# Shared expert first, routing weights turned at the tile's end, projection rows made by ScalarE

### Which function is being tuned?

```python
xn = layernorm(x)                                  # 8192 rows x 128
# state-space branch: a second norm, then a projection to 512 columns
xr = xn * rsqrt(mean(xn * xn) + 1e-6) * norm_w
x_branch, gate = split(xr @ W_in.T)
xc = silu(conv4(x_branch) + conv_b)
dt, Bp, Cp = soft_clamp(softplus(xc @ W_dt.T + b_dt)), xc @ W_B.T, xc @ W_C.T
# experts: 16 routed ones of 64 columns, two shared ones of 64
scores = sigmoid(xn @ router_weight.T)             # rows x 16
sc = scores + e_bias
group_scores = sum(top_k(sc by 4 groups of 4, 2))  # the best 2 groups stay
masked = where(group in top_k(group_scores, 2), sc, 0)
tidx = top_k(masked, 4)
tw = 2.5 * scores[tidx] / (sum(scores[tidx]) + 1e-20)
g = silu(sum_e tw_e * down_e(silu(gate_e(xn)) * up_e(xn)) + shared(xn))
x = x + s * g                                      # s: output of the scan
```

### Which lines change?

The shared pair becomes step 0, and routed experts are steps 1 to 8. The turn of the routing weights moves from after step 5 to between the gate product of step 8 and the down product of step 6, their copy behind the projection's copy; their store and loads move behind the stores of `dt`, `dtx` and `xc`. The norms move from step 5 to step 3, and VectorE makes only `xn`; ScalarE makes the projection's rows `xr` as `xn` times a factor of each row, and their turn moves ahead of step 6. The routing has 28 links instead of 35 and is spread over steps 1, 2, 4, 5 and 6. The diff, without the declarations:

```diff
...
@@ -267,18 +270,26 @@
                     load(k + 3, 1 - p)
                 if has_rows(kk):
                     store_diagonals(k - 1, 1)
+                if has_norms(kk):
+                    wait(xn_ok, xn_ok.at(k2))
+                    sp.dma_start(rows_of("xn", k2), xn[:]).then_inc(xn_st.sem, 16)
                 if has_routing(kk):
                     wait(G_ok, G_ok.at(k1))
                     sp.dma_start(rows_of("G", k1), G[:]).then_inc(G_st.sem, 16)
                 if has_rows(kk):
                     store_rows(k - 1)
+                if has_experts(kk):
+                    wait(dt_ok, dt_ok.at(k))
+                    sp.dma_start(rows_of("dt", k), dt[:]).then_inc(dt_st.sem, 16)
+                    wait(dtx_ok, dtx_ok.at(k))
+                    sp.dma_start(rows_of("dtx", k), dtx[:]).then_inc(dtx_st.sem, 16)
+                if has_routing(kk):
+                    wait(xc_ok, xc_ok.at(k1, 2))
+                    sp.dma_start(scratch["xc"][:, bass.ds(k1 * MT, MT)].rearrange("(c p) t -> p c t", p=P),
+                                 xc[:, 1 - p]).then_inc(xc_st.sem, 16)
                 if has_routing(kk):
                     wait(cT_ok, cT_ok.at(k1))
                     sp.dma_start(scratch["cs"][bass.ds(k1 * E_ALL, E_ALL), :], cT[:]).then_inc(c_st.sem, 16)
-                if has_norms(kk):
-                    wait(xn_ok, xn_ok.at(k2))
-                    sp.dma_start(rows_of("xn", k2), xn[:]).then_inc(xn_st.sem, 16)
-                if has_routing(kk):
                     wait(c_st, c_st.at(k1))
                     if has_rows(kk):
                         wait(hid_ok, hid_ok.at(k, 0))
@@ -289,15 +300,6 @@
                                              "(j h) t -> h j t", h=2)[h:h + 1].broadcast_to([64, 4, MT])).then_inc(
                                                  cb_ld[i].sems[1 - p], 16)
                 if has_experts(kk):
-                    wait(dt_ok, dt_ok.at(k))
-                    sp.dma_start(rows_of("dt", k), dt[:]).then_inc(dt_st.sem, 16)
-                    wait(dtx_ok, dtx_ok.at(k))
-                    sp.dma_start(rows_of("dtx", k), dtx[:]).then_inc(dtx_st.sem, 16)
-                if has_routing(kk):
-                    wait(xc_ok, xc_ok.at(k1, 2))
-                    sp.dma_start(scratch["xc"][:, bass.ds(k1 * MT, MT)].rearrange("(c p) t -> p c t", p=P),
-                                 xc[:, 1 - p]).then_inc(xc_st.sem, 16)
-                if has_experts(kk):
                     store_diagonals(k, 0)
 
             turns(sp, body)
@@ -320,12 +322,13 @@
 
             def weighted(k, p, j):
                 s = (p + j) % 2
-                if j % 4 == 0:
-                    pool.wait_ge(cb_ld[j // 4].sems[p], cb_ld[j // 4].at(k, p, 2))
+                e = j - 1
+                if e % 4 == 0:
+                    pool.wait_ge(cb_ld[e // 4].sems[p], cb_ld[e // 4].at(k, p, 2))
                     pool.sem_inc(spare, 1)
                 ready(down_ok, down_ok.at(k, j - 1))
                 pool.wait_ge(hb_ok.sem, hb_ok.at(k, j + 1))
-                pool.tensor_tensor(hid[:, s], hb[:, s], cb[:, p, j], ALU.mult).then_inc(hid_ok.sem, 1)
+                pool.tensor_tensor(hid[:, s], hb[:, s], cb[:, p, e], ALU.mult).then_inc(hid_ok.sem, 1)
 
             def roots(k):
                 step = [0]
@@ -339,13 +342,13 @@
 
                 ready(moments, moments.at(k))
                 link(pool.tensor_scalar(pt[:, 0], mv[:, :, 1], 1e-5, None, ALU.add))
-                link(pool.tensor_tensor(rstd[:, 0], pt[:, 0], mhalf[:], ALU.pow))
-                link(pool.tensor_tensor(pt[:, 1], rstd[:, 0], rstd[:, 0], ALU.mult))
+                link(pool.tensor_tensor(rstd[:], pt[:, 0], mhalf[:], ALU.pow))
+                link(pool.tensor_tensor(pt[:, 1], rstd[:], rstd[:], ALU.mult))
                 link(pool.tensor_tensor(pt[:, 2], pt[:, 1], mv[:, :, 1], ALU.mult))
                 link(pool.tensor_scalar(pt[:, 3], pt[:, 2], 1e-6, None, ALU.add))
-                link(pool.tensor_tensor(pt[:, 1], pt[:, 3], mhalf[:], ALU.pow))
-                link(pool.tensor_tensor(rstd[:, 1], pt[:, 1], rstd[:, 0], ALU.mult))
                 pool.sem_inc(rstd_ok.sem, 1)
+                ready(xr_ok, xr_ok.at(k, 0))
+                pool.tensor_tensor(rms[:], pt[:, 3], mhalf[:], ALU.pow).then_inc(rms_ok.sem, 1)
 
             def sum_taps(k, c, t):
 
@@ -359,16 +362,16 @@
                 if kk == -2:
                     roots(0)
                     return
-                for j in range(NJ - 1):
-                    if has_experts(kk):
+                for j in range(NJ):
+                    if has_experts(kk) and j >= 1:
                         weighted(k, p, j)
-                    if j == 1 and has_norms(kk):
+                    if j == 0 and has_norms(kk):
                         roots(k + 2)
                     if not has_routing(kk):
                         continue
                     if j == 0:
                         ready(xc_ok, xc_ok.at(k1, 0))
-                    for c, t in (((0, 1),), ((0, 2),), ((0, 3),), ((1, 1),), ((1, 2),), ((1, 3),), (), ())[j]:
+                    for c, t in (((0, 1),), ((0, 2),), ((0, 3),), ((1, 1),), ((1, 2),), ((1, 3),), (), (), ())[j]:
                         sum_taps(k1, c, t)
 
             turns(pool, body)
@@ -379,22 +382,25 @@
             tp_r.give(pe)
             pe.wait_ge(front_load, 16 * 3)
 
+            def w(j):
+                return (j - 1) % NJ
+
             def gate_up(k, p, j):
                 s = (p + j) % 2
                 pe.wait_ge(hb_ok.sem, hb_ok.at(k, j - 1))
-                pe.matmul(gu[:, s, 0], gate_w[:, j * P:(j + 1) * P], xnT[:, p], start=True, stop=True)
-                pe.matmul(gu[:, s, 1], up_w[:, j * P:(j + 1) * P], xnT[:, p], start=True,
+                pe.matmul(gu[:, s, 0], gate_w[:, w(j) * P:(w(j) + 1) * P], xnT[:, p], start=True, stop=True)
+                pe.matmul(gu[:, s, 1], up_w[:, w(j) * P:(w(j) + 1) * P], xnT[:, p], start=True,
                           stop=True).then_inc(gu_ok.sem, 1)
 
             def down(k, p, j):
                 s = (p + j) % 2
-                if j < NE:
-                    pe.wait_ge(hid_ok.sem, hid_ok.at(k, j + 1))
+                if j > 0:
+                    pe.wait_ge(hid_ok.sem, hid_ok.at(k, j))
                 else:
-                    pe.wait_ge(hb_ok.sem, hb_ok.at(k, NJ))
+                    pe.wait_ge(hb_ok.sem, hb_ok.at(k, 1))
                 if j == 0:
                     pe.wait_ge(g_ok.sem, g_ok.at(k, 0))
-                pe.matmul(py[:], down_w[:, j], hid[:, s], start=(j == 0), stop=(j == NJ - 1)).then_inc(down_ok.sem, 1)
+                pe.matmul(py[:], down_w[:, w(j)], hid[:, s], start=(j == 0), stop=(j == NJ - 1)).then_inc(down_ok.sem, 1)
 
             def logits_of(k, p):
                 pe.wait_ge(xnT_ok.sem, xnT_ok.at(k))
@@ -447,12 +453,13 @@
                 mm.then_inc(c_tp.sem, 1)
 
             def turn_xr(k):
-                pe.wait_ge(xn_ok.sem, xn_ok.at(k))
+                pe.wait_ge(xr_ok.sem, xr_ok.at(k))
                 for q in range(MQ):
                     mm = pe.transpose(one[:, q * P:(q + 1) * P], xr[:, q], ident[:])
                 mm.then_inc(tp_r.sem, 1)
 
             def turn_xn(k):
+                pe.wait_ge(xn_ok.sem, xn_ok.at(k))
                 for q in range(MQ):
                     mm = pe.transpose(one[:, q * P:(q + 1) * P], xn[:, q], ident[:])
                 mm.then_inc(tp_n.sem, 1)
@@ -501,17 +508,15 @@
                     if has_routing(kk):
                         pe.wait_ge(G_ok.sem, G_ok.at(k1))
                     turn_xc(k, p)
-                if has_routing(kk):
-                    pe.wait_ge(gr_ok.sem, gr_ok.at(k, 0))
-                    turn_c(k1)
+                if has_norms(kk):
+                    if has_routing(kk):
+                        pe.wait_ge(th_ok.sem, th_ok.at(k1))
+                    if has_rows(kk):
+                        pe.wait_ge(gr_ok.sem, gr_ok.at(k, 0))
+                    turn_xr(k2)
                 if has_experts(kk):
                     gate_up(k, p, 6)
                     down(k, p, 4)
-                if has_norms(kk):
-                    if has_routing(kk):
-                        pe.wait_ge(cT_ok.sem, cT_ok.at(k1))
-                    turn_xr(k2)
-                if has_experts(kk):
                     gate_up(k, p, 7)
                     down(k, p, 5)
                 if has_norms(kk):
@@ -524,8 +529,15 @@
                     project(k2)
                 if has_experts(kk):
                     gate_up(k, p, 8)
+                if has_routing(kk):
+                    if has_rows(kk):
+                        pe.wait_ge(gr_ok.sem, gr_ok.at(k, 0))
+                    turn_c(k1)
+                if has_experts(kk):
                     down(k, p, 6)
                 if has_norms(kk):
+                    if has_routing(kk):
+                        pe.wait_ge(cT_ok.sem, cT_ok.at(k1))
                     turn_xn(k2)
 
```

(125 more changed lines are left out.)

### Where does the old version spend its time?

The page is one execution under the profiler, slowest core; times in us unless marked ns, Lnnn a source line. Parts: engine busy times, 40 slices in busy tenths (PEclk is TensorE's granted clock), DMA queues, the critical chain, the costliest instruction groups (busy, mean ns, idle before and its releaser), DMA issues. The chain is left out here.

```text
span 1746.7 us, 32725 instructions
## 1 busy us (share of the span) xinstructions
PE 1466.3 (84%) x10128; PEld 899.8 (52%) x10128; DVE 1449.6 (83%) x2744; ACT 1177.8 (67%) x1917; POOL 1094.8 (63%) x724
## 2 busy tenths in 40 slices
PE   4988888888899895988898898989989847877766
PEld 2444444444444452555555555555655536666653
DVE  4778788888888873899889988999899939999967
ACT  3555555555555554889889878898898826666744
POOL 3555555555555553989898887989889744444300
PEclk9999999999989998699889869898788869999988
DMA  4566555555555567756555555565565342221003
GB/s 129 129 185 186 184 166 163 163 169 174 163 164 170 172 179 236 156 152 160 143 150 153 158 145 142 149 163 151 139 164 150 105 125 67 72 72 56 18 2 96
DMA packets 274965, 245.46 MB, mean 141 GB/s; under 512 B 22688, under 2 KB 244896, under 8 KB 274848
## 3 DMA queue, kind: packets, MB, share of 16 engines
q1 hardware_dynamic: 274848, 244.04, 49.9%
HBM read 159.54 MB, written 84.41 MB: 140 GB/s over the span
## 5 line engine op out<-in xcount | busy, mean ns | idle before, releaser
L1010 POOL TENSOR_TENSOR s_z<-s_a,s_dtb 128x1024 f32<-128x1024 f32 x256 | 597.1, 2369 | 8.3 <-DMA s_dtb<-dt 8.3
L1035 PE MATMUL s_U<-s_dtx,s_bd 32*128 32x256 f32 x2048 | 326.0, 445 | 60.6 <-DVE s_h L1199 42.4
L328 POOL TENSOR_TENSOR m_hid<-m_hb,m_cb 128x512 f32<-128x512 f32 x128 | 201.9, 1577 | 277.0 <-DVE m_hb L681 277.0
L1184 DVE TENSOR_TENSOR s_a<-s_h,s_dA 128x512 f32<-128x512 f32 x512 | 327.2, 680 | 11.8 <-ACT s_dA L1121 11.8
L1121 ACT ACTIVATE s_dA<-s_z 128x512 f32<-128x512 f32 x512 | 288.6, 596 | 57.9 <-DVE s_a L1184 56.0
L1199 DVE TENSOR_TENSOR s_h<-s_a,s_U 128x512 f32<-128x512 f32 x460 | 294.1, 680 | 4.0 <-PE s_U L1035 3.8
L1035 PEld LDWEIGHTS s_U<-s_dtx,s_bd 32*128 32x128 f32 x2048 | 202.2, 208 | 146.5 <-issue 62.6
L1113 ACT ACTIVATE s_z<-s_z 128x1024 f32<-128x1024 f32 x256 | 266.8, 1042 | 5.0 <-POOL s_z L1010 5.0
L550 ACT ACTIVATE m_sl<-m_gu 128x512 f32<-128x512 f32 x144 | 85.7, 595 | 225.0 <-PE m_gu L386 224.7
L1076 PE MATMUL s_Y<-s_h,s_cd 128*32 128x256 f32 x2048 | 162.6, 472 | 0.0
L385 PE MATMUL m_gu<-m_xnT,m_gate_w 128*128 128x512 f32 x288 | 161.6, 645 | 0.0
(11 more groups left out here) (180 smaller groups left out, 2590.7 us busy)
## 6 DMA issues: line engine op xcount, KB each, us to landing
m_cb<-cs SPq DMA_DIRECT2D x64, 512.0 KB, 8.6
bcd<-m_bcd SPq DMA_DIRECT2D x32, 1024.0 KB, 12.1
s_dtb<-dt SPq DMA_DIRECT2D x256, 128.0 KB, 2.9
s_dtx<-dtx SPq DMA_DIRECT2D x128, 128.0 KB, 3.0
s_bd<-bcd SPq DMA_DIRECT2D x128, 128.0 KB, 3.1
s_cd<-bcd SPq DMA_DIRECT2D x256, 64.0 KB, 2.7
G<-m_G SPq DMA_DIRECT2D x16, 512.0 KB, 3.0
xc<-m_xc SPq DMA_DIRECT2D x16, 512.0 KB, 11.2
```

Of the source, the lines that this page charges most:

```text
L328: pool.tensor_tensor(hid[:, s], hb[:, s], cb[:, p, j], ALU.mult).then_inc(hid_ok.sem, 1)
L1010: pool.tensor_tensor(z[:, t % ZR].rearrange("p (n d) -> p n d", n=4), a16[:], dtb[:, j % RING, t % 4].unsqueeze(1).broadcast_to([P, 4, DI] ...
L1035: mm = pe.matmul(U[:, t % 2, n // 2, n % 2 * DI:(n % 2 + 1) * DI], bd[r, s, q, n % 2 * P:(n % 2 + 1) * P], dtx[r, s, q], start=True, stop= ...
L1184: v.tensor_tensor(a[:, at], h[:, (t - 1) % HR, at], dA[:, at], ALU.mult).then_inc(v_ok.sem, 1)
```

### How fast was the old version?

| what | before |
|---|---|
| median of 3 runs | 1748.9 us (1741.02 to 1748.94) |
| profiled execution | 1748.5 us, span 1746.7 us |
| PE busy over the span | 1466.3 us (84%) |
| DVE busy | 1449.6 us (83%) |
| ACT busy | 1177.8 us (67%) |
| POOL busy | 1094.8 us (63%) |
| loads of the weights `m_cb<-cs` | 64 of 512 KB, 8.6 us from issue to landing |

### What was predicted before the run?

TensorE was taken as the engine nearest its limit, idling 5.07 us of a 41.1 us tile. Up to 6.0 us a tile removable, less 2.6 of new waits, leaves 3.4, times about 15 tiles 51 us: 1698 us, range 1676 to 1724.

### What happened to the run time?

Faster: a run takes 1.2% less time than it did.

The changed kernel takes 1724.2 us (median, 1721.28 to 1731.74), the kernel before, run beside it, 1746.3; the ratio is 0.988 with an interval of 0.984 to 0.9921, that is 14 to 28 us faster. The profiled executions have spans of 1719.5 and 1746.7 us.

The account below looks back on a forecast made before the run.

Parts of the forecast that it names:

- the first mechanism: Expert stage: moving the weights' turn to the tile's end and shortening the routing removes TensorE's wait, 9.8 us over three tiles.
- The 5.07 us that TensorE idles are the routing's and the rows' waits, so up to 6.0 us a tile can go: Expert stage: waits for routing weights, projection's rows and their copy explain all TensorE idling; removable 3.3 + 1.4 + 1.3 us.
- 4.7 us of old waits: Expert stage, per tile: the 3.3 and 1.4 us parts of the removable 6.0 us, without the 1.3 us of slowed products.
- About 2.6 us come back as new waits: Per tile, new waits for ScalarE's rows behind taps and halo, the last routing links, and the weights' copy: about 2.6 us.
- The last links behind the drive rows: Routing's end, behind the drive rows: expected as one of three new waits, together about 2.6 us a tile.
- The long wait costs a second time, 1.3 us a tile of half clock: Products behind TensorE's wait for the routing weights run slow, the gate product 1.91 us against 1.02; estimated 1.3 us a tile.
- The memory trip as the strongest way to a slower kernel: Weights' store and loads, begun at the tile's end, may hold the next tile's first weighted expert: 5 us a tile, 1775 us.

### Why was the prediction wrong?

The forecast was a gain of 51 us to 1698 us; measured are 1724.2 us, a gain of 22 us with an interval of 14 to 28. The direction and the first mechanism were right (TensorE's wait for the routing weights, 3.3 us a tile, is gone), the size was not.

**What made the kernel faster.** TensorE needs the drive rows (`dtx`), which VectorE makes, for the projection. Means over the same twelve steady tiles of each kernel, from the start of the SiLU of the tile's expert output to the end of the drive rows and from there to the next such SiLU; the ratio is to the kernel before as it ran beside each:

| kernel | to the drive rows | behind them | median us | ratio |
|---|---|---|---|---|
| before | 27.24 | 13.81 | 1746.3 | 1 |
| changed | 25.05 | 14.61 | 1724.2 | 0.988 |
| rows made by ScalarE, but early | 24.89 | 15.89 | 1741.7 | 0.9984 |
| rows made by VectorE again | 24.53 | 16.07 | 1738.8 | 0.995 |
| short routing alone | 25.66 | 15.35 | 1741.8 | 0.9977 |
| long routing in the changed kernel | 24.74 | 14.67 | 1729.1 | 0.99 |
| five links left out | 24.43 | 14.59 | 1712.8 | 0.9776 |
| five links left out, rows early | 23.50 | 14.55 | 1704.2 | 0.9757 |

The change brings the drive rows 2.19 us earlier and gives 0.80 back behind them, where TensorE now waits 0.76 us for the weights' copy. Ahead of the drive rows two things are gone: TensorE no longer stands 3.26 us a tile at the turn of the weights until VectorE has made its whole routing, and VectorE no longer makes the norms between the products of steps 5 and 6 (4.06 us in the kernel before, from 315.28 to 319.34). With the wait for the weights taken away by the short routing alone, the drive rows came 1.58 us earlier; how the 2.19 us divide between the two is not shown. That makes about 1.4 us a tile, 16.7 us over twelve steady tiles (492.6 less 475.9). The first tiles win 4.5 us more (the second such SiLU at 125.86 and not 130.35) and the last two lose 4.9 (62.8 us and not 57.9), together the 16.3 us by which the stage is shorter. In the last two tiles GpSimd waited 9.8 us for the weights' loads, and before for none; that this costs the 4.9 us is not shown by a run of its own.

**"The 5.07 us that TensorE idles are the routing's and the rows' waits, so up to 6.0 us a tile can go": this step failed.** The waits of an engine that works in order were added up as if each could be taken away by itself. Behind them stood another chain with hardly any slack, and its lines could be read before. From the timeline of the kernel before:

```profile
321.04 1.22 DVE L738 TENSOR_TENSOR m_dtx<-m_dt,m_pair 128x1024 f32<-128x1024 f32 x1
...
323.09 1.96 PE L409 MATMUL m_pair<-m_xrT,m_w_in 128*128 128x512 f32 x4 [0.41 <-ACT m_xrT L635]
```

The drive rows ended at 322.26 us, and TensorE was through with the work ahead of the projection at 322.68 (323.09 less its wait of 0.41): had TensorE alone come more than 0.42 us earlier, it would have waited for them.

The runs showed it from three sides. With the routing shortened alone in the kernel before, the wait for the weights vanished, TensorE stood 3.75 us a tile at the next turn, and the kernel took 1741.8 us. With ScalarE's rows made earlier in the changed kernel, the wait at their turn fell by 1.5 us a tile, that for the drive rows rose by 2.2, and it took 1741.7 us. Only with the rows early and five routing links between the products of steps 5 and 6 left out did both waits shrink, to a tile of 38.06 us and 1704.2 us.

In the terms of the sum: the forecast was 4.7 us of old waits less 2.6 of new ones, 2.1 us of idle time a tile, and 1.3 of half clock. Over the twelve steady tiles TensorE's idle time fell by 0.85 us a tile (4.64 to 3.79) and its busy time by 0.54 (36.41 to 35.87).

**"About 2.6 us come back as new waits": too small.** They were 3.78 us a tile. Two of the places that were named were there: ScalarE's rows behind taps and halo (1.94) and the weights' copy (0.76). The drive rows (0.49) and the width rows (0.59) weren't thought of. The last links behind the drive rows, also named, hold nothing in a steady tile: with seven more links there the kernel took 1729.1 us, against 1721.28 to 1731.74 of the changed one.

**"The long wait costs a second time, 1.3 us a tile of half clock": the term was laid on the wrong side.** Where TensorE waits for the drive rows anyway, the half clock ahead of them costs next to nothing. Two tiles of the changed kernel side by side, at a granted clock of 0.96 and of 1.00, took 40.09 and 40.10 us: what TensorE gains in the second it waits for the drive rows (1.2 us there, none in the first). In the kernel before it was the same: two tiles at 0.94 and 0.87 ahead of the drive rows (from 418.25 and 459.34 us) took 41.09 and 41.07 us, and the wait for the projection's rows, 1.53 us in the first, was gone in the second. So little of the 1.3 us was to be had, and the granted clock rose only from 0.95 to 0.97 in the steady stretch, since the wait of 1.93 us for the projection's rows is followed by half-clock products too. With five links left out TensorE waits for the drive rows in no steady tile, and there the half clock ahead of them does cost: of the nine tiles with a wait for the width rows, the five with half-clock products took 40.19 us in the mean, the four without 38.69.

Behind the drive rows it costs in full. With the projection's rows made early by ScalarE the drive rows come about as soon as in the changed kernel (24.89 and 25.05 us), but TensorE waits for them 2.70 us a tile, and the projection then takes 3.16 to 3.58 us in ten of twelve tiles and not 1.98. Two tiles of that kernel next to each other show the price: with the same stretch ahead (25.39 and 25.38 us) and nearly the same wait (2.75 and 2.66 us), the stretch behind was 16.08 us at a granted clock of 0.90 and 14.49 at 1.00. In the mean it is 1.28 us longer than in the changed kernel, the tile 1.12, and the stage ends 12.8 us later; the medians differ by 17.5, and where the other 4.7 us lie is not shown.

So the changed kernel owes much of its gain to luck: its rows come late, the wait for them stands ahead of the drive rows, where it costs little, and so keeps the wait right ahead of the projection short. When these rows came in time, made by VectorE at step 3 or earlier by ScalarE, the kernel took 1738.8 and 1741.7 us. The forecast did not see this.

**The memory trip as the strongest way to a slower kernel** was feared at 5 us a tile. In twelve steady tiles GpSimd waited for the loads twice, 2.0 us in all; in the last two, which are shorter, 9.8 us.

### What carries over to other kernels?

Before the waits of an engine are added up as a gain, look for the next event that holds the same engine, and ask how long after the present one it comes: a wait can shrink only by that slack. A shorter chain helps little where another wait stands right behind it. An independent chain, like the routing here, is best not put on its engine ahead of work that gates another engine: five links left out there were worth 37.5 us in one order and 11.4 in another; moving them behind was not tried. Making one operand earlier can cost time, if the engine then runs into one long wait just ahead of work that nothing hides: the projection's rows made earlier took 17.5 us from a gain of 22.

### What did the runs show of the hardware?

Small VectorE instructions with two inputs are stretched beside GpSimd. In the changed kernel (timeline, one tile):

```profile
345.36 1.26 POOL L357 TENSOR_TENSOR m_acc<-m_acc,m_tap 128x512 f32<-128x512 f32 x1
...
345.52 1.18 DVE L814 TENSOR_TENSOR m_r_sel<-m_r_cum,m_r_eq 128x64 f32<-128x64 f32 x1
346.74 0.22 DVE L815 TENSOR_TENSOR m_r_sel<-m_r_sel,m_r_le 128x64 f32<-128x64 f32 x1
...
352.12 6.62 POOL L331 TENSOR_TENSOR m_hid<-m_hb,m_cb 128x512 f32<-128x512 f32 x2 [2.09 <-DVE m_hb L703]
```

The first selection product ended 0.08 us after GpSimd's add and took 1.18 us; the next one, of the same shape, took 0.22 with GpSimd idle. So the cost of a routing link depends on what GpSimd does just then. It goes the other way too: in this tile two of GpSimd's weightings beside VectorE's diagonals took 6.62 us together, where one took 1.27 a few steps earlier. The Trainium skill, "SBUF — State Buffer", section "Who interferes with whom", says that a VectorE instruction with two SBUF inputs contends with a GpSimd instruction that reads SBUF, and that the two engines' shared ports are a lock held for the whole instruction; the trace agrees, with 1.18 us against 0.22.

It is not two inputs alone: `m_dt<-m_ab`, with one input, took 1.20 us in the kernel with five links left out and the rows early, where it began during GpSimd's add, and 0.69 in the changed kernel, where it began 0.17 us ahead of GpSimd's weighting, which then took 1.66.

TensorE's granted clock fell to half (1.2 of 2.4 GHz) behind waits of 2.66 to 2.75 us in ten of twelve steady tiles, with the projection's rows made early by ScalarE, and stayed full in two. Behind waits of 1.92 to 2.02 us in the changed kernel it fell in seven of twelve. Behind waits of 1.35 to 1.44 us, with five links left out and the rows early, it stayed full in all twelve.
